# Expert gates on the inner values, seven experts summed in PSUM, and new orders of the image and text work

### What does this kernel compute?

```python
hx = _layernorm(x, ln_g, ln_b)
# q, k, v from hx; normalised heads; causal softmax attention gives o
y = o.transpose(0, 2, 1, 3).reshape(b, n, d) @ Wo
gate = jax.nn.softmax(y @ gate_W + gate_b, axis=-1)
hid = jax.nn.gelu(jnp.einsum('bnd,edf->bnef', y, W1) + b1)
eo = jnp.einsum('bnef,efd->bned', hid, W2) + b2
out = jnp.einsum('bned,bne->bnd', eo, gate)      # 8 experts, inner width 512
# at the top level:  h = h + out
```

```python
x = x + ctx @ Wo[l] + bo[l]
h2 = layer_norm(x, ln2_g[l], ln2_b[l])
x = x + jax.nn.gelu(h2 @ W1[l] + b1[l], approximate=False) @ W2[l] + b2[l]
```

### What does the change do?

- The gate is multiplied into the inner values ahead of the down product, for experts 1 to 7, whose down products then accumulate in one PSUM bank; expert 0 is gated as before. The gated output biases are added to `acc` by VectorE.
- The residual's own rows are transposed to channels (turn_rows) ahead of the attention's scores and are added to `acc` with expert 0. At the end two transposes of 128 columns and one of 39 are copied and stored in three parts.
- The text's inner bias goes into PSUM as two float32r products (b1_high, b1_low) instead of one float32 product; GpSimd makes the parts.
- The normalisations take scalar_tensor_tensor instead of tensor_scalar; the scaling of the features (f_turn, x_f_turn) and of the queries (f_query) goes from VectorE to ScalarE.
- TEXT_AFTER and KEEP_WARM are new tables (129 products of zeros asked for instead of 148), some waits of TensorE, VectorE and GpSimd stand in another order, and four early tiles lie elsewhere in SBUF.

```diff
@@ image_steps, expert_steps
-        main += [("scores", u)] + [("embed", 0)] * (u == EMBED_AFTER) + [("text_mask", 0)] * (u == EMBED_AFTER + 2)
+        main += [("scores", u)] + [("embed", 0)] * (u == EMBED_AFTER) + [("text_mask", 0), ("text_bias", 0)] * (u == EMBED_AFTER + 2)
...
+    main.insert(main.index(("f_turn_probs", 0)) + 1, ("turn_rows", 0))
...
+        if e >= 1:
+            steps.append(("gate_hidden", e))
         steps.append(("down", e))
@@ KEEP_WARM and TEXT_AFTER, the new tables
 KEEP_WARM = {
-    ('scores', 2): 11, ('scores', 3): 1, ('scores', 4): 12, ('t_turn1', 0): 2, ('t_project', 0): 1,
-    ('t_turn_a', 0): 5, ('t_turn_b', 0): 8, ('values', 0): 1, ('turned', 2): 4, ('t_turn2', 0): 1,
-    ('t_values', 1): 1, ('values', 8): 5, ('t_down', 1): 6, ('lin_keys', 0): 2, ('t_turn2', 2): 13, ('t_down', 2): 2, ('t_turn1', 3): 2, ('lin_state', 0): 2, ('t_turn_a', 3): 3, ('lin_scores', 2): 1, ('lin_turn_out', 3): 3, ('x_scores', 0): 2, ('x_project_out', 0): 9, ('f_lengths', 0): 6, ('f_turn_keys', 1): 3,
-    ('x_f_turn', 0): 2, ('x_f_kv', 0): 1, ('x_f_lengths', 0): 17, ('x_f_turn_keys', 0): 5, ('x_f_scores', 0): 4, ('f_turn_probs', 2): 5, ('x_f_turn_probs', 0): 2, ('f_turn_probs', 3): 2, ('gate', 0): 1, ('up', 0): 3
+    ('scores', 2): 10, ('scores', 3): 1, ('scores', 4): 11, ('t_project', 0): 6, ('scores', 6): 1,
+    ('t_turn_a', 0): 8, ('max_rows', 0): 1, ('turned', 2): 1, ('values', 6): 1, ('values', 8): 7, ('t_turn_a', 2): 2, ('lin_scores', 0): 1, ('t_turn2', 2): 3, ('f_kv', 0): 2, ('f_lengths', 0): 15, ('x_project', 0): 3,
+    ('f_turn_keys', 0): 1, ('f_turn_keys', 1): 8, ('f_scores', 0): 2, ('x_turn_out', 0): 4, ('x_project_out', 0): 5, ('f_turn_probs', 0): 1, ('turn_rows', 0): 1, ('x_f_kv', 0): 5, ('f_turn_probs', 1): 1,
+    ('x_f_lengths', 0): 1, ('x_f_turn_keys', 0): 5, ('x_f_scores', 0): 4, ('f_values', 3): 8,
+    ('x_f_turn_probs', 0): 1, ('x_f_values', 0): 4, ('gate', 0): 1, ('up', 0): 4
 }
 
 
 TEXT_AFTER = {
-    "tensor": (6, 6, 8, 9, 9, 10, 13, 17, 17, 18, 24, 26, 27, 30, 33, 34, 36, 47, 47, 48, 53, 54, 55, 57, 58, 58, 59,
-        60, 60, 61, 62, 64, 65, 66, 68, 69, 69, 71, 73, 74, 79, 79, 79, 80, 82, 85, 85, 88, 91, 91, 93,
-        93, 98, 101),
-    "scalar": (1, 1, 1, 1, 1, 4, 4, 6, 7, 8, 8, 8, 15, 15, 19, 19, 22, 23, 23, 25, 26, 26, 26, 27, 27, 27, 27, 28, 29,
-        29, 30, 32, 36, 38, 38, 40, 43, 44),
-    "vector": (5, 7, 9, 9, 10, 11, 12, 14, 15, 17, 22, 22, 24, 26, 27, 29, 35, 36, 36, 37, 39, 39, 39, 40, 40, 40, 41,
-        41, 43, 44, 44, 47, 48, 48, 48, 52, 52, 53, 55, 56, 59, 62, 64, 64, 66, 67, 67, 69, 71),
-    "pool": (0, 5, 8, 10, 15, 20, 21, 23, 24, 24, 28, 29, 29),
+    "tensor": (6, 6, 8, 9, 10, 10, 14, 19, 21, 23, 28, 30, 34, 37, 38, 39, 41, 45, 46, 48, 52, 53, 55, 60, 61, 61, 61,
+        62, 63, 65, 66, 68, 69, 71, 73, 74, 75, 79, 79, 81, 86, 86, 87, 89, 90, 91, 91, 94, 94, 97, 97,
+        97, 102, 102),
+    "scalar": (1, 1, 1, 1, 1, 5, 5, 7, 9, 9, 11, 11, 15, 15, 18, 18, 22, 26, 26, 26, 26, 26, 27, 28, 28, 28, 30, 30,
+        35, 36, 36, 39, 42, 42, 44, 44, 46, 47, 47),
+    "vector": (5, 7, 9, 9, 10, 11, 13, 13, 18, 20, 24, 27, 27, 28, 28, 33, 33, 35, 36, 37, 39, 39, 40, 41, 41, 41, 44,
+        44, 47, 48, 48, 51, 52, 52, 54, 56, 56, 57, 61, 62, 63, 65, 65, 67, 67, 67, 70, 70),
+    "pool": (5, 6, 6, 9, 17, 22, 22, 25, 27, 29, 30, 30, 30),
@@ sync, the stores
             sp.wait_ge(S["fin_done"], 1)
-            sp.dma_start(out_img, seq[0:OWN, :, :]).then_inc(S["stored"], 16)
+            sp.dma_start(out_img[:, 0, :], out_rows[:, 0, :]).then_inc(S["stored"], 16)
+            sp.wait_ge(S["fin_copied"], 1)
+            sp.dma_start(out_img[:, 1, :], out_rows[:, 1, :]).then_inc(S["stored"], 16)
             sp.wait_ge(S["fin_done"], 2)
-            sp.dma_start(out_txt, seq_t[0:OWNT, :]).then_inc(S["stored"], 16)
-            sp.wait_ge(S["stored"], 32)
+            sp.dma_start(out_txt, out_t[:, :]).then_inc(S["stored"], 16)
+            sp.wait_ge(S["stored"], 48)
@@ gpsimd
+            def text_bias(_):
+                pool.wait_ge(S["in_b1"], 16)
+                pool.tensor_copy(b1_high[:, :], txt_b1[:, :])
+                pool.tensor_copy(picked[:, :, :], ident[:, 0:KT * LAYERS].unsqueeze(2).broadcast_to([P, KT * LAYERS, TXT]))
+                pool.drain()
+                pool.tensor_tensor(b1_low[:, :], txt_b1[:, :], b1_high[:, :].bitcast(F32), ALU.subtract).then_inc(S["b1_split"], 1)
@@ tensor
+            def turn_rows(_):
+                pe.wait_ge(*x_at("dve", "f_moments"))
+                pe.wait_ge(S["rq_done"], 1)
+                pe.wait_ge(S["resid"], TT)
+                for i in range(TT):
+                    transpose(ps[:, 5, i * OWN:i * OWN + P], seq[:, i, :])
+                transpose(ps[:, 5, NOWN:NOWN + TXT], seq_t[:, :], TXT).then_inc(S["res_full"], 1)
...
                 if e < 2:
                     pe.wait_ge(S["gt_done"], 1)
+                elif e == 2:
+                    pe.wait_ge(S["gs_done"], 1)
                 else:
-                    pe.wait_ge(S["gs_done"], e - 1)
+                    pe.wait_ge(S["gs_used"], e - 2)
...
-                if e >= 2:
-                    pe.wait_ge(S["acc_used"], e - 1)
-                out = ps[:, 2 + e % 2, 0:NALL]
+                out = ps[:, 3 if e == 0 else 2, 0:NALL]
                 for f in range(EK):
-                    pe.wait_ge(S["gelu"], EK * e + f + 1)
-                    mm = product(out, w2[:, e * EK + f, :], hid[:, e % 2, f, :], start=(f == 0), stop=(f == EK - 1))
+                    if e == 0:
+                        pe.wait_ge(S["gelu"], f + 1)
+                    else:
+                        pe.wait_ge(S["hid_gated"], EK * (e - 1) + f + 1)
+                    mm = product(out, w2[:, e * EK + f, :], hid[:, e % 2, f, :], start=(e <= 1 and f == 0), stop=(e in (0, E - 1) and f == EK - 1))
                 mm.then_inc(S["down_full"], 1)
 
             def finish(_):
-                pe.wait_ge(S["acc_done"], 1)
-                pe.wait_ge(S["gs_done"], E)
-                for i in range(TT):
-                    mm = transpose(ps[0:OWN, 4, i * P:(i + 1) * P], acc[:, i * OWN:(i + 1) * OWN])
-                mm.then_inc(S["fin_full"], 1)
-                transpose(ps[0:OWNT, 5, 0:D], acc[:, NOWN:NOWN + OWNT]).then_inc(S["fin_full"], 1)
+                for k in range(2):
+                    pe.wait_ge(S["acc_done"], k + 1)
+                    transpose(ps[:, k, 0:D], acc[:, k * P:(k + 1) * P]).then_inc(S["fin_full"], 1)
+                transpose(ps[0:OWNT, TA, 0:D], acc[:, NOWN:NOWN + OWNT]).then_inc(S["fin_full"], 1)
...
-                product(ps[:, TA, 0:KT * TXT], txt_b1[:, :], cst[:, l * KT:(l + 1) * KT].unsqueeze(2).broadcast_to([P, KT, TXT]), stop=False)
+                for part in (b1_high, b1_low):
+                    product(ps[:, TA, 0:KT * TXT], part[:, :], picked[:, l * KT:(l + 1) * KT, :].rearrange("p j t -> p (j t)"),
+                            start=(part is b1_high), stop=False)
@@ scalar
+            def f_turn(k):
+                act.wait_ge(S["ft_full"], k + 1)
+                half = slice(k * TOK // 2, (k + 1) * TOK // 2)
+                act.activation(fT[:, half], ps[:, 5, half], ACT.Identity, scale=col("fg"), bias=col("fc")).then_inc(S["ft_done"], 1)
...
+            def turn_rows(_):
+                act.wait_ge(S["res_full"], 1)
+                copy(resT[:, :], ps[:, 5, 0:NROWS]).then_inc(S["res_done"], 1)
...
-                act.wait_ge(S["gs_full"], e + 1)
-                if e >= 2:
-                    act.wait_ge(S["acc_used"], e - 1)
-                copy(gate_b[:, e % 2, :], ps[:, 4 + e % 2, 0:NALL]).then_inc(S["gs_done"], 1)
+                if e == 0:
+                    act.wait_ge(S["gs_full"], 1)
+                    copy(gate_b[:, :], ps[:, 4, 0:NALL]).then_inc(S["gs_done"], 1)
+
+            def finish(_):
+                act.wait_ge(S["fin_full"], 2)
+                copy(out_rows[:, 1, :], ps[:, 1, 0:D]).then_inc(S["fin_copied"], 1)
@@ vector
-            def normalise(dst, x, mean, rate):
-                return dve.tensor_scalar(dst, x, mean, rate, ALU.subtract, ALU.mult)
+            def normalise(dst, x, mean, rate, n=P):
+                return dve.scalar_tensor_tensor(dst, x, mean, rate.broadcast_to([n, D]), ALU.subtract, ALU.mult)
...
+            def gate_hidden(e):
+                dve.wait_ge(S["gs_full"], e + 1)
+                for f in range(EK):
+                    dve.wait_ge(S["gelu"], EK * e + f + 1)
+                    dve.tensor_tensor(hid[:, e % 2, f, :], ps[:, 4 + e % 2, 0:NALL], hid[:, e % 2, f, :], ALU.mult).then_inc(S["hid_gated"], 1)
+
             def gate_out(e):
-                dve.wait_ge(S["gs_done"], e + 1)
-                dve.wait_ge(S["down_full"], e + 1)
+
                 if e == 0:
+                    dve.wait_ge(S["down_full"], 1)
+                    dve.wait_ge(S["gs_done"], 1)
```

(103 more changed lines are left out.)

16 lines of the change are left out of this document (7 added, 9 removed).

### Where does the old version spend its time?

How to read it: one execution, slowest core, us unless ns; L and a number is a source line. 1 busy time by engine, 2 the same in 40 slices (tenths; PEclk the granted TensorE clock), 3 DMA queues, 4 the chain that set the end, 5 groups by cost and what they waited for, 6 DMA issues and landing times.

```text
span 179.4 us, 3124 instructions; the slowest of 8 cores (177.3 to 179.4 us)
## 1 busy us (share of the span) xinstructions
PE 164.8 (92%) x1161; PEld 122.8 (68%) x1161; DVE 94.0 (52%) x253; ACT 75.5 (42%) x162; POOL 33.4 (19%) x72
## 2 busy tenths in 40 slices
PE   7898899999999989799989898899989999999971
PEld 5366588889898546375777885675757677777751
DVE  3178963676803866068675666685662412222242
ACT  2152327633376652722203603142463855555500
POOL 6034011200432141040034134513200000000000
PEclk9999999999999999999999999999999999999998
DMA  6759999994000000000000000000000000000001
GB/s 84 161 128 207 283 285 275 262 329 160 4 2 0 0 0 4 0 2 0 5 0 4 0 0 0 0 4 0 2 0 4 0 0 0 4 0 2 0 0 34
DMA packets 5227, 10.06 MB, mean 56 GB/s; under 512 B 1155, under 2 KB 1988, under 8 KB 5212
## 3 DMA queue, kind: packets, MB, share of 16 engines
q1 hardware_dynamic: 4948, 9.78, 20.4%
q10 hardware_dynamic: 232, 0.04, 0.2%
q0 software_dynamic: 32, 0.04, 0.1%
HBM read 9.71 MB, written 0.15 MB: 55 GB/s over the span
## 4 chain that ended last, share of the span: by engine, by line
PE 63%; issue 16%; DVE 9%; POOL 4%; DMA 3%; ACT 2%; DVEq 1%; POOLq 1%; SPq 0%
PE ps L568 58%; PE ps L565 5%; DMA xT<-in_xT 3%; POOL tx_rs L468 1%; POOLq L489 1%; DVE tkbd L1530 1%; POOL xf L490 1%; DVE xl L1361 1%; DVE nmax L1329 1%; POOL lqbd L483 1%; DVE fp L1457 0%; ACT fp L1157 0%; POOL xfr L468 0%; DVE tx_n L1361 0%; DVE tok_o L1347 0%
## 5 line engine op out<-in xcount | busy, mean ns | idle before, releaser
L568 PE MATMUL ps<-warm 128*128 128x252 bf16 (+2 forms) x138 | 25.7, 313 | 1.3 <-POOL warm L439 1.3
L1182 ACT ACTIVATE hid<-ps,cols 128x296 f32<-128x296 f32 x32 | 15.8, 506 | 9.1 <-PE ps L568 9.1
L568 PEld LDWEIGHTS ps<-warm 128*128 128x128 bf16 x138 | 13.8, 107 | 7.1 <-issue 2.3
L568 PE MATMUL ps<-y_all,w 128*128 128x296 f32 x64 | 17.2, 414 | 0.2 <-DVE y_all L1466 0.2
L568 PE MATMUL ps<-hid,w 128*128 128x296 f32 x64 | 17.1, 412 | 0.0
L568 PE MATMUL ps<-v_tok,probT 128*128 128x65 f32 x128 | 16.2, 270 | 0.2 <-ACT probT L1108 0.2
L568 PEld LDWEIGHTS ps<-v_tok,probT 128*128 128x128 f32 x128 | 15.8, 191 | 0.7 <-ACT probT L1108 0.5
L568 PEld LDWEIGHTS ps<-y_all,w 128*128 128x128 f32 x64 | 12.0, 190 | 4.2 <-DVE y_all L1466 0.6
L1108 ACT ACTIVATE probT<-ps 128x512 f32<-128x512 f32 x16 | 9.4, 593 | 13.0 <-PE ps L568 12.9
L568 PEld LDWEIGHTS ps<-hid,w 128*128 128x128 f32 x64 | 11.8, 190 | 3.3
L1501 DVE SCALAR_TENSOR_TENSOR gated<-ps,cols,gate_b 128x296 f32<-128x296 f32 x7 | 3.7, 526 | 19.4 <-PE ps L568 19.4
(11 more groups left out here) (289 smaller groups left out, 315.5 us busy)
## 6 DMA issues: line engine op xcount, KB each, us to landing
w<-in_w SPq DMA_DIRECT2D x16, 256.0 KB, 12.6
txt_w<-in_txt_w SPq DMA_DIRECT2D x3, 768.0 KB, 14.5
lin_w<-in_lin_w SPq DMA_DIRECT2D x1, 640.0 KB, 13.2
txt_w<-in_txt_w SPq DMA_DIRECT2D x1, 512.0 KB, 5.1
rows<-in_rows SPq DMA_DIRECT2D x1, 308.0 KB
ffn_w<-in_ffn_w SPq DMA_DIRECT2D x1, 260.0 KB, 12.9
tok_w<-in_tok_w SPq DMA_DIRECT2D x2, 128.0 KB, 3.5
xT<-in_xT SPq DMA_DIRECT2D x1, 256.0 KB, 4.6
```

The lines of the kernel that those rows point to most:

```text
L568: return pe.matmul(dst, lhsT, rhs, start=start, stop=stop, skip_group_check=True)
L1182: act.activation(hid[:, e % 2, f, :], ps[:, (0, 1, TA, TB)[f], 0:NALL], ACT.Gelu_apprx_tanh, bias=col("eb", e * EK + f)).then_inc(S["gelu" ...
```

### How fast was the old version?

| | |
|---|---|
| median of 3 runs | 181.16 us (180.53 to 202.73) |
| the profiled execution | 181.22 us |
| its span on the slowest core | 179.4 us (177.3 to 179.4 over the cores) |
| TensorE (PE) busy | 164.8 us, 92% |
| VectorE (DVE) busy | 94.0 us, 52% |
| ScalarE (ACT) busy | 75.5 us, 42% |
| GpSimd (POOL) busy | 33.4 us, 19% |
| chain that ended last | PE 63%, issue 16%, DVE 9%, POOL 4%, DMA 3%, ACT 2% |

### What was predicted before the run?

TensorE was taken to set the experts' pace, with only the tail after them on the path. Tail 0.9 + normalisations 0.7 + idle products 0.5 - transposes 0.5 + orders 0.9 = 2.5 us won: 178.7 us, 8 in 10 between 175.5 and 181.4.

### Faster or slower?

The edit cost 1.8% of the run time.

The changed kernel takes 183.94 us (median of 4 runs, 183.21 to 184.87) against 181.18 us before: 1.0175 times the time, with a 95% interval of 1.0115 to 1.0235. It is slower, and both the predicted 178.7 us and the range up to 181.4 us missed it. In some executions of every kernel here, the one before too, two neighbouring cores show a granted clock of 0.81 through most of the expert stage and take some 6 us more (a mean clock of 0.94 to 0.96 over the span); where a run has such pairs, its other cores are read. The profiled execution took 183.29 us, span 181.5 us.

What follows compares the result with a forecast made beforehand.

Steps and rivals of the forecast that it cites:

- the new orders give perhaps 0.9 us: Ahead of the experts: the changed orders of waits were forecast to win perhaps 0.9 us.
- The experts keep their period: Experts: TensorE sets the pace with the same matmuls left, so the 4.12 us period was forecast not to change.
- The products of the gate are hidden behind TensorE: Experts: VectorE's four products at 0.53 us and bias term, about 2.7 of 4.12 us, were forecast to stay hidden.
- Expert 1 alone waits, a few tenths: Start of the experts: only expert 1 can wait, a few tenths, because expert 0's sums stand before its products.
- The tail wins 0.9 us: After the last down product: 0.8 us from a shorter sum, 0.4 from a copy, less 0.3; about 0.9 won.
- the stores: End of the kernel: three stores issued instead of two, forecast to cost 0.5 us more.
- The text's normalisations win 0.08 us each, 0.7 us together: Text, ahead of the experts: nine normalisations of 363 ns in another form, 0.08 us less each, 0.7 us together.
- Fewer idle products win 0.5 us: Ahead of the experts: 129 idle products instead of 148, 0.27 to 0.31 us each, overlapping; may give 0.5 us.
- the residual's transposes cost as much: Ahead of the experts: the residual's five transposes were forecast to cost 0.5 us back.
- the forecast's terms ahead of the experts: Before the experts: normalisations 0.7, idle products 0.5 and new orders 0.9 us won, residual's transposes 0.5 us lost.
- The forecast's way to a slower kernel: Text layers: TensorE at 1.2 GHz for some 12 us of dense work, doubling 6 us; about 185 us; slower: chance 0.07.
- The forecast sum: Whole kernel: tail and terms ahead of the experts together, 2.5 us won, giving 178.7 us.

### Why was the prediction wrong?

The main cause of the slower time (183.94 us against 181.18) is the place of one GpSimd step. The change puts GpSimd's first text step (the rate of layer 0's first normalisation) behind the text mask and behind the new split of the text bias. VectorE then stands up to 4.1 us at the normalisation and TensorE 2.2 to 3.9 us at the transpose of it, on all eight cores; on seven of them TensorE's clock then falls from 2.4 to 1.2 GHz for some microseconds of busy work. With this one step put back ahead of mask and split, the cores that kept their clock in the experts took 174.5 us in the mean instead of 177.9. Put into the kernel before alone, the split with its late place took 185.1 us against 179.7 to 181.2; on the profiled core 0 of it, 3.7 of 5.0 us are the wait and the early fall of the clock, and 1.35 us a second fall of the clock in the middle of the kernel, whose cause is open. The same split with the step ahead of it measured 1.0024 of the kernel before (0.9957 to 1.0091).

- The step that failed is the term "the new orders give perhaps 0.9 us" won. It rested on no row. As they stand, the orders cost time instead, by GpSimd's: over the eight cores the first text transpose comes 10.7 us after the first query copy, where it came 7.8 before (+2.9), and the stretch from there to the first transpose of the row maxima takes 7.3 us instead of 6.6 (+0.7). With the one step put back these are 7.5 to 7.6 us and 6.0 us. The diff showed it: GpSimd's list began with 5 instead of 0, and the new step stood ahead of the place 5.
- The split bias was not priced on GpSimd at all. It takes 2.0 us there (16.27 to 18.31 on the slowest core). Behind the fills of constant tiles and the mask, which stand ahead of it, it keeps GpSimd busy until 18.3 us, though the statistic that the rate needs was ready at 14.6. The forecast held neither this work nor the wait behind it, and so put both at nothing.
- The experts keep their period: right, 4.13 us against 4.12. The products of the gate are hidden behind TensorE: right, at 0.46 us each where 0.53 had been taken. Expert 1 alone waits, a few tenths: right, 0.3 us (from the copy of the attention's output y, which opens the experts, to the last down products it is 30.25 us instead of 29.96).
- The tail wins 0.9 us: right in kind, too small. It won 1.65 us (5.4 to 3.75). From the first sum to the transposes it won 0.79 us, where 0.8 had been forecast, and from there to the end of the last sum or copy 0.54 instead of 0.4. The mis-sized term is the stores: one more was to cost 0.5 us, of which the sum took only 0.3, but from the end of the last copy to the end of the span it is 2.4 us instead of 2.7. The first of the three stores is issued at 178.79 us, while the copies still run, so the last one goes out 0.56 us behind the last copy, where it was 0.41 before; why the end then follows sooner, 1.8 us behind that issue instead of 2.3, no row shows.
- The text's normalisations win 0.08 us each, 0.7 us together: wrong. They take 347 ns instead of 363, so nine win 0.14 us; on full tiles they take 544 ns instead of 520.
- Fewer idle products win 0.5 us, and the residual's transposes cost as much: no run parts these. From the transposes of the row maxima to the experts, the cores that kept their clock took 115.9 us instead of 116.8. With the one step put back the whole way from the query copy to the experts is 1.65 us shorter than before (129.4 us instead of 131.0). That is close to the 1.6 us to which the forecast's terms ahead of the experts add up, but the agreement is luck, since the normalisations won a fifth of their share of it and no run parts the other terms.
- The forecast's way to a slower kernel was a fall of the clock for 12 us, by fewer idle products and new orders, which would cost 6 us and end at about 185 us; it had a chance of 0.07. The clock did fall, but behind TensorE's stand at the start: with 22 idle products in that stand it stayed at 2.4 GHz on all eight cores, and the stretch behind took 5.9 to 6.0 us. This fall cost 1 to 2.2 us on a core, not 6, and the wait, which that way did not have, cost the rest; that its 185 us lies near the measured 183.9 is luck.

The forecast sum was 2.5 us won. With the one GpSimd step set back, the cores with a full clock took about 174.5 us where such cores of the kernel before took about 177.5: what the change has otherwise is worth 3 us on such a core. In the time of the slowest core this gain stays hidden: it was 182.4 us in the median on each of two further chips, because in all but one of the 11 runs at least one pair of cores ran the experts at 0.81 of the clock. Set against the runs of the kernel before that had such a pair too (medians 186.9 and 185.6 us on the same two chips), it is 3 us or more shorter there as well. In the one run without a pair, of 181.08 us, two cores had a mean clock of 0.971; the kernel before took 179.7 to 181.3 us in its runs without one. Why the clock falls so often with the step set back is open, and so is what the slowest core would take without it.

### What carries over to other kernels?

When a change gives an engine new work early in the program, look up in that engine's order what stands behind it and who waits for that, even where the engine is busy only 19% of the span: one step that came 3 us late at the start cost more than the new end won. Price such a delay with the clock behind it: an idle stand of TensorE of 2.3 to 3.9 us was followed by 0.4 to 1.6 us more than before in the next stretch on seven cores, 1 to 2.2 us more than with the stand filled. And set orders against a trace in which the gather of the text's rows ends late: on the slowest core of the changed kernel it ended last of all, GpSimd going on at 13.5 us where the others did at 10.4 to 11.5.

### What did the runs show of the hardware?

**Nearly equal stands, different clocks.** In the changed kernel core 3 stood 2.19 us and kept 1.00; cores 0 and 1 stood 2.30 and 2.29 us and show 0.54 and 0.62 between 16 and 20 us. Core 3 was the fastest of its run (176.8 us). On another chip core 6 of the same kernel stood 2.28 us and kept 1.00, while core 1 stood 1.87 us and shows 0.69 between 16 and 20 us; and in the kernel before with nothing but the split bias and the late step, core 5 stood 0.99 us and shows 0.65. So the length of that one stand does not tell whether the clock falls.

**A second fall of the clock in the middle.** Between 70 and 90 us single cores drop below full clock in several kernels: core 2 of the kernel before (0.83 between 70 and 80 us), core 6 of the changed one (0.80), cores 4 and 6 with the GpSimd step set back (0.66 and 0.52), and six cores of the kernel before with nothing but the split bias and the late step (0.83 to 0.90). The way from the row maxima to the experts is then 1.5 to 4.3 us longer than on the other cores. The cause is open.

**Pairs of cores at 0.81 in the experts.** With the GpSimd step set back, one window of core 7 and the same of core 3, in one execution, show for core 7 (busy us of PE, PEld, DVE, ACT and POOL, each with its count; then the granted clock, the DMA share and GB/s):

```profile
154.00:170.00 16.00, 16.00 (x56) 11.82 (x55) 6.05 (x15) 6.20 (x13) 0.00 (x0) 0.81 0.01 2
```

and core 3:

```profile
154.00:170.00 16.00, 16.00 (x67) 12.16 (x65) 8.00 (x20) 6.30 (x13) 0.00 (x0) 1.00 0.00 1
```

In the same 16 us core 7 issues 56 matmuls and core 3 67, a ratio of 0.84. The low clock came in neighbours, 0 with 1, 2 with 3 and so on, from a few us after the start of the experts to the end. In the profiled runs such pairs had reached the copy of y within 0.7 us of each other, each counted from its own first instruction, and pairs more than 1 us apart never showed it; but cores 2 and 3, and 4 and 5, of this run were 0.14 and 0.08 us apart and kept 1.00 up to 170 us. The Trainium skill, "TensorE: Matmul & The Clock Gate", Part 1, tells of a peak-current limit that takes a whole die to 13/16 once a third core of it runs dense matmuls. 13/16 is 0.8125 and agrees with the 0.81 here; the scope does not in this run, since cores 4 and 5, of the same die as 6 and 7, and all four cores of the other die ran the same dense experts at 1.00 while 6 and 7 had 0.81. The one execution of 198.82 us, in which cores 4 to 7 had a mean clock of 0.82 to 0.84, left no trace to tell.

**The gather takes 6 to 9 us, and varies.** From the start of GpSimd's gather to its next memset behind the drain it took 5.7 to 8.1 us over the cores before and 7.0 to 9.2 in the changed kernel, though no run here changed the gather; with the GpSimd step set back it was 6.6 to 7.9 us. Before, GpSimd had room for that; with the late order it goes straight into the first normalisation. What makes it vary is open.
